# Rows of the routed slots worked out in two pieces inside the last shared blocks, and expert 2's weights loaded ahead of the last base store

## The edit

`know_rows` becomes a generator with one `yield` in it. Its first piece runs on VectorE in block 14, behind that block's low part and ahead of the split of expert 1's second matrix; its second piece runs in block 15, ahead of that block's product. The loads of expert 2's three matrices move from the loop behind the base stores to a place ahead of the last base store, with the same waits for the buffers that they fill.

```diff
                     sp.dma_start(listed[:], slot_list.rearrange("(s p) c -> p s c", p=P)).then_inc(list_loaded, 16)
+                    for m in range(3):
+                        sp.wait_ge(w_lo_ready, 4 + m)
+                        load_weights(2, m)
                 sp.wait_ge(added, TPB * (b + 1))
                 sp.dma_start(bases[b], x_res[:, TPB * b:TPB * b + TPB, :]).then_inc(base_stored, 16)
-            with sp.Fori(2, EXPERTS) as n:
+            with sp.Fori(3, EXPERTS) as n:
                 for m in range(3):
                     sp.wait_ge(w_lo_ready, n * 3 + (m - 2))
                     load_weights(n, m)
...
                 done(dve.tensor_tensor(first_of[:, 0, :], free_of[:], first_of[:, 0, :], ALU.add))
+                yield
                 own.inc(dve.tensor_copy(first_of[:, 1, 0:1], first_of[:, 0, 0:1]))
...
             routing = route()
+            rows_of_slots = know_rows()
             for g in range(BLOCKS):
                 parts = turn_parts(g)
                 part(parts[0])
                 if g >= 3:
                     next(routing, None)
+                if g == BLOCKS - 1:
+                    next(rows_of_slots, None)
                 dve.wait_ge(shared_up, 2 * g + 2)
...
                 dve.tensor_tensor(sh_lo[g % 2], product[:], sh_hi[g % 2].bitcast(F32), ALU.subtract)\
                    .then_inc(shared_lo, 1)
+                if g == BLOCKS - 2:
+                    for _ in routing:
+                        pass
+                    next(rows_of_slots)
...
-            for _ in routing:
+            for _ in rows_of_slots:
                 pass
-            know_rows()
             for i, bank in enumerate(SHARED_OUT):
```

## The computation

```python
def _expert_ffn(x, w1, wg, w2):
    return jax.nn.silu(x @ w1) * (x @ wg) @ w2
output = _expert_ffn(x, Ws1, Wsg, Ws2)                      # the shared expert
gate_probas = jax.nn.softmax(x @ gate_w + gate_b, axis=-1)
_, topk_idxs = jax.lax.top_k(gate_probas + biases, TOP_K)   # 3 of 7
topk_probas = jnp.take_along_axis(gate_probas, topk_idxs, axis=-1)
topk_probas = topk_probas / jnp.sum(topk_probas, axis=-1, keepdims=True)
for e in range(NUM_ROUTED):
    w_e = jnp.sum(topk_probas * (topk_idxs == e), axis=-1)
    output = output + _expert_ffn(x, W1[e], Wg[e], W2[e]) * w_e[..., None]
return output                                               # x = x + output
```

## Where the time went without the edit

| what | value |
|---|---|
| time, median of 3 runs (lowest to highest) | 2495.02 us (2494.61 to 2500.56) |
| profiled execution: its own time | 2492.89 us |
| profiled execution: span of the records | 2491.1 us |
| TensorE (PE) matmul busy | 2191.6 us (88% of the span) |
| VectorE (DVE) busy | 1416.3 us (57%) |
| ScalarE (ACT) busy | 1038.7 us (42%) |
| mean granted TensorE clock | 0.957 of full |

### Profiler output for the unedited kernel

The page is one execution under the profiler, slowest core; times in us unless marked ns, Lnnn a source line. Parts: engine busy times, 40 slices in busy tenths (PEclk is TensorE's granted clock), DMA queues, the critical chain, the costliest instruction groups (busy, mean ns, idle before and its releaser), DMA issues. The chain is left out here.

```text
span 2491.1 us, 39313 instructions
## 1 busy us (share of the span) xinstructions
PE 2191.6 (88%) x12122; PEld 1821.0 (73%) x12123; DVE 1416.3 (57%) x3144; ACT 1038.7 (42%) x2327; POOL 403.6 (16%) x488
## 2 busy tenths in 40 slices
PE   5787787489998769999999999999699799999997
PEld 4565665367776657888888888888478578788785
DVE  4645636577775556778787777787542432422421
ACT  3755738144443444444444444444421322422421
POOL 0100101243441220000000000000116022322321
PEclk9999989789999889999999999999899899999998
DMA  6130312300000101011000110000412343533432
GB/s 181 39 87 18 90 43 56 135 1 0 0 0 1 40 13 43 22 35 30 18 25 24 32 30 17 26 26 5 156 35 36 122 122 59 136 75 59 105 56 40
DMA packets 60555, 126.97 MB, mean 51 GB/s; under 512 B 16144, under 2 KB 18704, under 8 KB 56864
## 3 DMA queue, kind: packets, MB, share of 16 engines
q1 hardware_dynamic: 46816, 97.41, 13.4%
q0 software_dynamic: 13632, 28.37, 6.3%
HBM read 79.04 MB, written 22.65 MB: 41 GB/s over the span
## 5 line engine op out<-in xcount | busy, mean ns | idle before, releaser
L2483 PE MATMUL e_psum<-e_w_hi,e_xt_hi 128*128 (+1 forms) x464 | 187.8, 405 | 13.1 <-DVE e_w_lo L2372 7.2
L2483 PE MATMUL e_psum<-e_w_hi,e_xt_lo 128*128 (+1 forms) x464 | 182.9, 394 | 0.0
L2483 PE MATMUL e_psum<-e_w_lo,e_xt_hi 128*128 (+1 forms) x464 | 182.7, 394 | 0.0
L1509 ACT ACTIVATE d_probs<-d_probs,d_low 128x128 f32<-128x128 f32 (+3 forms) x256 | 142.3, 557 | 76.3 <-DVE d_low L1597 76.2
L1626 DVE SCALAR_TENSOR_TENSOR x_res<-d_psum,d_rinv,x_res 128x512 f32<-128x512 f32 x256 | 172.8, 739 | 1.1 <-PE d_psum L1644 1.1
L364 DVE CUSTOM_DVE_ANT_0 a_masked<-a_psum,a_mask 128x256 f32<-128x256 f32 (+3 forms) x256 | 114.9, 487 | 102.5 <-PE a_psum L476 95.2
L488 PE MATMUL a_psum<-ident,a_probs 128*128 128x128 f32 x640 | 94.9, 303 | 64.4 <-DVE a_probs_t L379 37.5
L309 ACT ACTIVATE a_probs<-a_masked,a_low 128x256 f32<-128x256 f32 (+3 forms) x256 | 140.5, 561 | 8.7 <-DVE a_low L364 8.7
L2461 DVE TENSOR_TENSOR e_product<-e_gated,e_psum 128x512 f32<-128x512 f32 x54 | 37.1, 687 | 186.6 <-PE e_psum L2483 186.6
L488 PEld LDWEIGHTS a_psum<-ident,a_probs 128*128 128x128 f32 x640 | 81.2, 156 | 77.1 <-ACT a_probs_t L285 51.2
L2047 POOL MEMSET e_minus_half<- 128x4 f32 x1 | 0.1, 101 | 843.2 <-POOLq L68 843.2
(11 more groups left out here) (358 smaller groups left out, 6438.9 us busy)
## 6 DMA issues: line engine op xcount, KB each, us to landing
e_raw<-d_weights_dram SPq DMA_DIRECT2D x24, 1024.0 KB, 7.6
head_raw<-c_heads_dram SPq DMA_DIRECT2D x16, 768.0 KB, 4.4
a_q_stack<-a_qk_hi SPq DMA_DIRECT2D x32, 256.0 KB, 3.7
a_xn<-b_weights_dram SPq DMA_DIRECT2D x8, 1024.0 KB, 7.0
b_raw<-b_weights_dram SPq DMA_DIRECT2D x8, 1024.0 KB, 4.9
a_q_stack<-a_qk_lo SPq DMA_DIRECT2D x16, 256.0 KB, 4.4
d_z_even<-d_z_lo SPq DMA_DIRECT2D x64, 64.0 KB, 2.0
d_z_odd<-d_z_lo SPq DMA_DIRECT2D x64, 64.0 KB, 2.0
```

Of the source, the lines that this page charges most:

```text
L1509: act.activation(part, part, ACT.Exp, bias=low[:, n.off % 2, i:i + 1], scale=-1.0, accum_out=rowsum[:, n.off % 2, i:i + 1]).then_inc(exp_r ...
L2483: ins = pe.matmul(out, a, c, start=first and i == 0, stop=last and i == 2)
```

## Measured

About level: a run takes 0.28% less time than it did.

The changed kernel took 2488.82 us (median of 16 runs, 2483.93 to 2498.82) against 2496.11 us for the kernel before (16 runs, the three of the table above among them): ratio 0.9972, 95% interval 0.9962 to 0.9983. That is 0.28% of 2496.11 us, about 7.0 us, faster (4.2 to 9.5 by the interval).

A forecast was written before the change was run, and what follows sets the result against it. The prediction took TensorE's wait for the serial path through know_rows into slot 0 as the bound; 6.8 us from the path plus 1.0 us of clock made 7.8 us, forecasting 2487.2 us, range 2483.0 to 2491.5.

The forecast's parts named there:

- The gain on this path: Between the shared expert and slot 0: with know_rows off the serial path, slot 0's low part ends 6.8 us earlier.
- block 15's product: On VectorE in block 15: the surplus of know_rows' two pieces over the idle time makes this product some 1 us late.
- the last additions to `x_res`: On VectorE behind the last split: they begin near 1947.8 instead of 1951.56 and end near 1950.3.
- slot 0's low part: On VectorE ahead of slot 0: it follows the additions and ends near 1951.0 instead of 1957.79.
- The gather: Slot 0's rows: issued near 1942.5, landing under the last shared matmuls even if expert 2's loads double its 3.29 us.
- the rival: Expert 2's loads share DMA engines with the first gathers, slot 1's rows come late: 2497 us; no separate chance given.
- The clock: TensorE after the wait ahead of slot 0: half of about 2 us lost at clock 0.50 comes back, 1.0 us.
- The loads of expert 2: Weight loads moved ahead: they bring little, since expert 2's weights had already landed when its split began; no size given.
- Everything later: Behind the start of the slots: a chain on TensorE that shifts as a whole, with no further gain counted.

## Afterwards

### Why the prediction was nearly right, and which step of it missed

**The main cause: know_rows left the serial path into slot 0.** A slot is a group of 128 token rows for one expert; slots follow one another behind the 16 blocks of the shared expert, of which 14 and 15 are the last two. Before, VectorE worked out the row numbers for 4.9 us behind the last split of expert 1's weights, and the gather of slot 0's rows (3.29 us), the transposes, the high part and the low part all waited for them. The change puts this work for the most part into idle time of VectorE in blocks 14 and 15. From block 14's product to slot 0's first matmul the kernel went from 24.88 us to 17.75, 7.13 us less, against 7.0 us (4.2 to 9.5) between the timed runs. With the rows in two pieces and the weight loads put back, that part took 17.76 us and the kernel 2488.25 us, ratio 0.9972, just as the whole change; with the loads moved and know_rows left whole it took 24.90 us, and the kernel 1.0007 of the time before.

**The gain on this path was predicted at 6.8 us and measured 7.13.** The terms were nearly right. The prediction made block 15's product about 1 us late, since both pieces do not quite fit into the idle time; it was 0.86 us late, of which TensorE felt 0.32. It put the last additions to `x_res` 14.63 us behind block 14's product (1947.8 less 1933.17); they began 14.42 behind it. It had slot 0's low part end 17.8 us behind that product; it ended after 17.5, because it follows the additions with no gap.

**The gather was predicted to land under the last shared matmuls, even beside expert 2's loads.** It was issued at 1945.44, and the transposes that need it began at 1950.07, right behind the last shared matmul, with no idle time. It took 3.4 us, not twice the 3.29 of before. So the rival, in which loads and gathers collide and eat the gain, did not come about.

**The clock is the step that missed.** The prediction saw TensorE at a clock of 0.50 for 4.2 us after the long wait, priced it at about 2 us, and counted half, 1.0 us, as won, because the wait shrinks from about 9 us to under 4. The wait did shrink, from 8.52 and 1.69 us around the transposes to 3.14, but the return was 0.03 us: slots 0 and 1 took 7.82 + 8.13 = 15.95 us before and 7.41 + 8.51 = 15.92 after. Slot 0 alone became 0.41 us shorter. Slot 1 became 0.38 us longer behind a wait of 7.17 us that the change leaves as it was; it took from 7.60 to 8.51 us in seven traces with this same wait, so whether its 0.38 us belongs to the change is not shown. The shorter wait, 3.14 us, still brings the clock down, only at another moment. TensorE's timeline in the changed kernel shows this; the starts of successive matmuls are 0.23 us apart, then 0.43:

```profile
1954.35 0.40 PE L2493 MATMUL e_psum<-e_w_hi,e_xt_lo 128*128 128x512 f32 x1
1954.58 0.40 PE L2493 MATMUL e_psum<-e_w_hi,e_xt_hi 128*128 128x512 f32 x1
1954.82 0.47 PE L2493 MATMUL e_psum<-e_w_lo,e_xt_hi 128*128 128x512 f32 x1
1955.08 0.63 PE L2493 MATMUL e_psum<-e_w_hi,e_xt_lo 128*128 128x512 f32 x1
1955.51 0.63 PE L2493 MATMUL e_psum<-e_w_hi,e_xt_hi 128*128 128x512 f32 x1
```

The work resumed at 1953.81 at the full 2.4 GHz, fell to 1.2 GHz 1.27 us later, and came back after another 3.4 us. When ten matmuls without a use filled the wait, slot 0 ran at 1.00 and took 5.82 us instead of 7.41 in both executions tried; the timed runs, 2487.47 us against 2488.82, do not tell these kernels apart. So the wait of 3.14 us still costs 1.59 us of clock in slot 0; behind the long waits of the kernel before it had been 2.00 (7.82 less 5.82). The term was mis-sized: 1.0 us was counted, and two executions of the changed kernel returned 0.03 and 0.06 in slots 0 and 1. It is not a fixed size either: with the weight loads put back and the same wait of 3.13 us, one execution took 7.14 + 7.84 = 14.98 us there and so returned 0.97.

**The loads of expert 2 were predicted to bring little; they bring nothing that the runs can show.** The reason given, that these weights had landed before they were wanted, holds for the kernel before, as far as the first two matrices show it: ScalarE's copies of them follow slot 0's high part with no idle time.

```profile
1967.80 3.70 ACT L2169 ACTIVATE e_w_hi<-e_raw 128x2048 fp32r<-128x2048 f32 x2
```

The prediction added that moving them keeps that so once everything starts earlier; with the rows in two pieces and no move of the loads, ScalarE's pair of copies took 3.90 us instead of 3.70, and VectorE's split behind it was not later.

**Everything later was predicted to shift as a whole, and did:** from slot 3's product to the end it is 487.04 us before and 487.07 after.

Sum: 6.8 + 1.0 = 7.8 us predicted; 7.13 + 0.03 (slots 0 and 1) - 0.07 (all behind them) = 7.09 us measured in the traces, and 7.0 us by the timed runs, whose interval (4.2 to 9.5) holds both sums. That the total came so near is in part luck: the path gave 0.33 us more than was counted, and the clock 0.97 less. The prediction gave a chance of 0.52 to a gain above 0.3% and 0.45 to a smaller change either way; the gain of 0.28% (0.17 to 0.38) lies just short of that border, and the interval holds both sides.

### What to carry to other kernels

When the engine that sets the end waits for a serial chain between two stages, move work that depends only on earlier results into idle time of its engine in the stage before; the gain is the chain's length less the next chain that now ends last (here the last split, the additions and the low part), and here it was predicted from the rows to within 0.33 us. A wait that gets shorter does not give back its clock in proportion: the low clock cost slot 0 about 2.0 us behind waits of 8.5 and 1.7 us, still 1.3 to 1.6 us behind a wait of 3.1 us, and nothing where added matmuls left 0.8 us of it. A transfer that had landed before it was wanted brings nothing when it is issued earlier, so look first at whether the engine that uses it ever waited for it.

### What the runs showed of the hardware

TensorE's clock can fall after the work has resumed: in the changed kernel it went to 0.5 at 1.27 us into slot 0, and in a second execution at 1.33 us, behind a wait of 3.14 us in which TensorE did nothing and, ahead of it, four transposes (0.60 us). In another execution with the same wait of 3.13 us, that of the kernel with the rows in two pieces alone, slot 0 began at half clock and was back at full after six matmuls; its slots 0 and 1 took 7.14 + 7.84 us against 7.41 + 8.51. So the place of the fall, and up to a microsecond in these two slots, differs between executions or kernels with the same wait. One kernel shows such a spread too: behind the same wait of 7.17 us, slot 1 of the kernel with ten added matmuls began with eight slow matmuls in one execution and twelve in the other, and took 7.60 and 8.37 us. The Trainium skill, page "TensorE: Matmul & The Clock Gate", section "Part 1: The HAM clock gate (the "warmup" mystery)", states that the low clock is the resting state, which activity releases, and that the number of slow matmuls varies from run to run of one kernel; on the latter these two traces agree.

One of seven traces, the first with ten added matmuls, showed slot 3 fall to a mean clock of 0.82 from slot 2's product to its own, 1.57 us lost, where the others stayed at 1.00; what brought that about stays open.
